# Strain attention: bands weighed every fourth slot, copied eight slots behind TensorE, the shift in six halves, the mask added by TensorE

**Profiler page.** The page is one execution under the profiler, slowest core; times in us unless marked ns, Lnnn a source line. Parts: engine busy times, 40 slices in busy tenths (PEclk is TensorE's granted clock), DMA queues, the critical chain, the costliest instruction groups (busy, mean ns, idle before and its releaser), DMA issues. The chain is left out here.

```text
span 5773.9 us, 98069 instructions
## 1 busy us (share of the span) xinstructions
PE 4272.9 (74%) x39193; PEld 2769.3 (48%) x39193; DVE 3154.0 (55%) x4751; ACT 2743.9 (48%) x4218; POOL 1970.4 (34%) x1513
## 2 busy tenths in 40 slices
PE   6897798799689668886665866766666665287668
PEld 3785597488389523334643722322222223165443
DVE  6446644744744357773222257777877775252442
ACT  5223422522422236564324478888878885162112
POOL 3332332432333142200405345555555553450000
PEclk9888888888888779997867987878878886587878
DMA  3000000000000122220111212121212122021000
GB/s 126 2 2 1 1 2 2 1 2 2 0 2 2 50 68 75 73 70 18 46 50 50 76 57 44 23 44 23 44 22 44 22 44 44 30 67 46 0 0 15
DMA packets 154488, 186.56 MB, mean 32 GB/s; under 512 B 79904, under 2 KB 120488, under 8 KB 150600
## 3 DMA queue, kind: packets, MB, share of 16 engines
q1 hardware_dynamic: 142440, 158.13, 10.7%
q0 software_dynamic: 11616, 22.39, 1.2%
HBM read 99.25 MB, written 83.04 MB: 32 GB/s over the span
## 5 line engine op out<-in xcount | busy, mean ns | idle before, releaser
L2172 ACT ACTIVATE strain_soft<-strain_soft,strain_pos 128x1024 f32<-128x1024 f32 x1024 | 1089.2, 1139 | 146.6 <-DVE strain_soft L1990 146.4
L1990 POOL TENSOR_TENSOR strain_soft<-strain_feats 128x1024 f32<-128x1024 f32 x384 | 827.5, 2163 | 651.6 <-PE strain_p_l L2110 637.6
L2110 PE MATMUL strain_p_l<-strain_soft,par_L 128*32 128x512 f32 x4096 | 639.0, 716 | 478.4 <-DVE strain_raw L2203 252.4
L1990 DVE TENSOR_TENSOR strain_soft<-strain_feats,strain_p_f 128x1024 f32<-128x1024 f32 x640 | 753.0, 1213 | 203.7 <-PE strain_p_l L2110 200.8
L2727 ACT ACTIVATE delta_ysb<-delta_ps 128x256 f32<-128x256 f32 (+1 forms) x384 | 146.9, 383 | 709.0 <-PE delta_ps L2514 617.8
L2110 PEld LDWEIGHTS strain_p_l<-strain_soft,par_L 128*32 128x32 f32 x4096 | 96.3, 119 | 794.1 <-ACT strain_soft L2172 399.8
L1433 ACT ACTIVATE heads_probs<-heads_p 128x512 f32<-128x512 f32 (+3 forms) x768 | 335.4, 489 | 297.2 <-PE heads_p L1331 248.8
L2449 POOL TENSOR_TENSOR delta_vT<-delta_vT,par_L0a 128x256 f32<-128x256 f32 x384 | 278.9, 741 | 485.7 <-DVE delta_tt L2808 219.9
L1472 DVE TENSOR_REDUCE heads_tops<-heads_p 128x2 f32<-128x1024 f32 (+3 forms) x384 | 351.4, 953 | 116.1 <-PE heads_p L1354 80.3
L2832 DVE SCALAR_TENSOR_TENSOR delta_acc<-delta_raw,par_L0a,delta_acc 128x1024 f32<-128x1024 f32 x216 | 366.9, 1721 | 26.0 <-ACT delta_acc L2675 20.8
L2425 POOL TENSOR_TENSOR delta_square<-delta_qkT 128x512 f32<-128x512 f32 x128 | 194.9, 1543 | 305.1 <-ACT delta_qkT L2663 305.1
(11 more groups left out here) (533 smaller groups left out, 8876.6 us busy)
## 6 DMA issues: line engine op xcount, KB each, us to landing
strain_band<-bands SPq DMA_DIRECT2D x16, 2048.0 KB, 7.7
heads_ring<-image SPq DMA_DIRECT2D x64, 256.0 KB, 3.9
bands<-strain_weight SPq DMA_DIRECT2D x32, 512.0 KB, 11.2
exp_got<-sent SPq DMA_DIRECT2D x97, 132.0 KB, 2.2
image<-heads_parts SPq DMA_DIRECT2D x48, 256.0 KB, 2.7
sent<-fill SPq DMA_DIRECT2D x26, 396.0 KB, 4.3
results<-heads_taken SPq DMA_DIRECT2D x32, 256.0 KB, 2.0
exp_home<-back SPq DMA_DIRECT2D x16, 512.0 KB, 3.8
```

Of the source, the lines that this page charges most:

```text
L1990: neng.tensor_tensor(soft[:, o % FOLD, :], feats[:, group % 2, order(o) + 1:order(o) + 1 + T], of, ALU.subtract).then_inc(sem, 1)
L2110: last = nc.tensor.matmul(p_l[quarter, m % 2, :], core.w("L2a_out")[:, at:at + 32], soft[:, 2 * pair + par, half * BLK:(half + 1) * BLK], ...
L2172: nc.scalar.activation(soft[:, o % FOLD, :], soft[:, o % FOLD, :], ACT.Gelu, bias=pos[:, order(o):order(o) + 1]).then_inc(gelu_s, 1)
```

**Old kernel.**

| | before |
|---|---|
| time, median of 3 runs | 5776.76 us (5764.89 to 5786.56) |
| profiled execution, its own time | 5775.72 us |
| its span | 5773.9 us |
| mean granted clock of TensorE | 0.818 |
| ACT busy in the whole span | 2743.9 us (48%) |
| Gelu of the slots, L2172, x1024 | 1089.2 us busy, 146.6 us idle before them |
| DVE subtractions, L1990, x640 | 753.0 us busy, mean 1213 ns |
| POOL subtractions, L1990, x384 | 827.5 us busy, mean 2163 ns |
| TensorE reductions, L2110, x4096 | 639.0 us busy |
| first and last Gelu of the part | start at 3375.1 and 4840.3 us |

**Reference program.**

```python
disp = (x @ W_disp.T).reshape(Bx, Tx, NH, BD).transpose(0, 2, 1, 3)
val = (x @ W_val.T).reshape(Bx, Tx, NH, HS).transpose(0, 2, 1, 3)
...
strain = disp_win - disp[:, :, :, None, :]
fused = strain @ strain_fused_w.T + strain_fused_b
bond_feats, damage_feats = (fused[..., :BD], fused[..., BD:])
pos_feat = rel_pos_emb[:delta] @ pos_proj_w.T
bond_logits = (gelu(bond_feats + pos_feat) @ bond_out_w.T)[..., 0]
damage = jax.nn.sigmoid((gelu(damage_feats) @ damage_out_w.T)[..., 0] + damage_out_b)
logits = bond_logits - damage * 10.0
cmask = jnp.arange(Tx)[:, None] - delta + 1 + jnp.arange(delta)[None, :] >= 0
logits = jnp.where(cmask, logits, -jnp.inf)
weights = jax.nn.softmax(logits, axis=-1)
val_win = jnp.pad(val, pad)[:, :, idx, :]
out = jnp.einsum('bhtw,bhtwd->bhtd', weights, val_win)
out = out.transpose(0, 2, 1, 3).reshape(Bx, Tx, Cx)
return out @ c_proj_w.T
```

**Change tried.** Bands are weighed at every fourth slot (53, 57, ..., counted from the group's first slot) instead of every second from slot 50. Every copy that VectorE makes from the PSUM tile p_t (values, bands, results) now stands exactly eight slots behind the TensorE step that filled it; one function, turns_at, gives the order to both engines. The shift is cut in two halves of the heads, three steps each, one step every second slot from slot 24 (before: three whole steps at 24, 26 and 28). The row sum is cut in two as well. The mask is no longer added by VectorE: TensorE adds it with one matmul of the identity onto the tile that turn_back has just written, once in every fold. ScalarE's copy of a fold's sums stands after slot 3 of the next fold instead of slot 1.

```diff
@@ -1931,7 +1931,9 @@
 FOLD = 8
 FOLDS = WIN // FOLD
 ALL = NB * GROUPS
-VALUE_AT, DAMAGE_AT, SHIFT_AT, TURN_AT, EXP_AT, SUM_AT, WEIGH_AT, BAND_AT, OUTPUT_AT = 8, 13, 24, 24, 33, 44, 50, 58, 76
+BANDS = 8
+VALUE_AT, DAMAGE_AT, SHIFT_AT, TURN_AT, EXP_AT, SUM_AT, WEIGH_AT, OUTPUT_AT = 11, 13, 24, 39, 33, 44, 53, 100
+AHEAD_BY = FOLD
 
 
 def strain_attention(core, scratch):
@@ -1973,15 +1975,23 @@
         def order(o):
             return o - o % FOLD + (o % 2) * 4 + o % FOLD // 2
 
+        def turns_at(group, o):
+
+            b, g = group // GROUPS, group % GROUPS
+            if g == GROUPS - 1 and b + 1 < NB and o in range(VALUE_AT, VALUE_AT + 16, 4):
+                yield "value", b + 1, (o - VALUE_AT) // 4
+            if g == 1 and b > 0 and o in range(TURN_AT, TURN_AT + 16, 4):
+                i = (o - TURN_AT) // 4
+                yield ("y" if i < 2 else "out"), b - 1, i % 2
+            for q, since in ((group - 2, o + WIN), (group - 1, o)):
+                if q >= 0 and since in range(WEIGH_AT, WEIGH_AT + 4 * BANDS + 1, 4):
+                    yield "band", q, (since - WEIGH_AT) // 4
+
         turns = [("value", 0, i) for i in range(4)]
-        for group in range(ALL + 1):
-            b, g = group // GROUPS, group % GROUPS
-            if g == 1 and b > 0:
-                turns += [("y", b - 1, i) for i in range(2)] + [("out", b - 1, i) for i in range(2)]
-            if g == GROUPS - 1 and b + 1 < NB:
-                turns += [("value", b + 1, i) for i in range(4)]
-            if group > 0:
-                turns += [("band", group - 1, i) for i in range(GH * QT // 4)]
+        for group in range(ALL):
+            for o in range(WIN):
+                turns += [turn for turn in turns_at(group, o) if turn[0] != "band" or turn[2] < BANDS]
+        turns += [("band", ALL - 2, i) for i in range((WIN - WEIGH_AT) // 4 + 1, BANDS)] + [("band", ALL - 1, i) for i in range(BANDS)]
         turns += [("y", NB - 1, i) for i in range(2)] + [("out", NB - 1, i) for i in range(2)]
         turn_at = {turn: n for n, turn in enumerate(turns)}
 
@@ -2046,9 +2056,12 @@
 
             def turn_back(m):
                 pe.wait_ge(rows_s, m + 1)
-                for t in range(4):
-                    last = nc.tensor.transpose(p_l[:, m % 2, t * P:(t + 1) * P], rows[:, t * P:(t + 1) * P], ident)
-                last.then_inc(back_s, 1)
+                for t in (1, 2, 3, 0):
+                    nc.tensor.transpose(p_l[:, m % 2, t * P:(t + 1) * P], rows[:, t * P:(t + 1) * P], ident)
+                fold = m % FOLDS
+                early = p_l[:, m % 2, 0:2 * GH * FOLD].rearrange("p (w k) -> p w k", k=2 * GH)[:, :, 0:GH]
+                nc.tensor.matmul(early, ident, core.w("L2a_mask")[:, fold * FOLD:(fold + 1) * FOLD].rearrange("p (w o) -> p w o", o=1)
+                                 .to_broadcast([P, FOLD, GH]), start=False, stop=True, skip_group_check=True).then_inc(back_s, 1)
 
             def values(b, i):
                 reach(pe, moved_s, turn_at[("value", b, i)])
@@ -2115,16 +2128,16 @@
                         turn_back(m - 1)
                     if o == 15 and group + 1 < ALL:
                         project(group + 1)
-                    if g == GROUPS - 1 and b + 1 < NB and (o - VALUE_AT) % 4 == 3 and VALUE_AT < o < VALUE_AT + 16:
-                        values(b + 1, (o - VALUE_AT) // 4)
-                    if g == 1 and b > 0 and (o - TURN_AT) % 4 == 3 and TURN_AT < o < TURN_AT + 16:
-                        results(b - 1, (o - TURN_AT) // 4)
-                    for q, since in ((group - 2, o + WIN), (group - 1, o)):
-                        if q >= 0 and WEIGH_AT <= since <= WEIGH_AT + 17:
-                            weigh(q, (since - WEIGH_AT) // 2)
-            for i in range((WIN - WEIGH_AT) // 2, GH * QT // 4 + 1):
+                    for what, q, i in turns_at(group, o):
+                        if what == "value":
+                            values(q, i)
+                        elif what == "band":
+                            weigh(q, i)
+                        else:
+                            results(q, i if what == "y" else i + 2)
+            turn_back(ALL * FOLDS - 1)
+            for i in range((WIN - WEIGH_AT) // 4 + 1, BANDS + 1):
                 weigh(ALL - 2, i)
-            turn_back(ALL * FOLDS - 1)
             for i in range(GH * QT // 4 + 1):
                 weigh(ALL - 1, i)
             for i in range(4):
@@ -2155,7 +2168,7 @@
                                      bias=half_bias[:, :], scale=0.5).then_inc(sig_s, 1)
 
             def exponential(group):
-                act.wait_ge(shift_s, group + 1)
+                act.wait_ge(shift_s, group * 2 + 2)
                 act.wait_ge(zeroed, 64)
                 reach(act, wrote, group * 32)
                 nc.scalar.activation(weight[:, :, :], raw[:, group % 2, 0:GH * QT, :], ACT.Exp).then_inc(exp_s, 1)
@@ -2171,7 +2184,7 @@
                     act.wait_ge(diff_p if mine else diff_v, group * (pool_share if mine else vec_share) + before + 1)
                     nc.scalar.activation(soft[:, o % FOLD, :], soft[:, o % FOLD, :], ACT.Gelu,
                                          bias=pos[:, order(o):order(o) + 1]).then_inc(gelu_s, 1)
-                    if o % FOLD == 1 and group + o > 1:
+                    if o % FOLD == 3 and group + o > 3:
                         collect_rows(group * FOLDS + o // FOLD - 1)
                     if group >= 1 and o == DAMAGE_AT:
                         damage(group - 1)
@@ -2203,33 +2216,32 @@
                     last = nc.vector.tensor_copy(to[:, half * 4:half * 4 + 4, :, :], of[:, half, :, :, :])
                 last.then_inc(raw_s, 1)
 
+            halves = [slice(0, GH * QT // 2), slice(GH * QT // 2, GH * QT)]
+
             def shifts(group, part):
-                bond, hurt = raw[:, group % 2, 0:GH * QT, :], raw[:, group % 2, GH * QT:, :]
-                if part == 0:
+                bond, hurt, n = raw[:, group % 2, 0:GH * QT, :], raw[:, group % 2, GH * QT:, :], halves[part % 2]
+                if part < 2:
 
 
                     dve.wait_ge(sig_s, group + 1)
-                    nc.vector.scalar_tensor_tensor(out=bond, in0=hurt, scalar=-5.0, in1=bond, op0=ALU.mult,
+                    nc.vector.scalar_tensor_tensor(out=bond[:, n, :], in0=hurt[:, n, :], scalar=-5.0, in1=bond[:, n, :], op0=ALU.mult,
                                                    op1=ALU.add).then_inc(chain_s, 1)
-                    dve.wait_ge(chain_s, group * 5 + 1)
-                    early = bond.rearrange("p (h t) w -> p h t w", t=QT)[:, :, 0, :]
-                    nc.vector.tensor_tensor(
-                        early, early, core.w("L2a_mask").rearrange("p (o w) -> p o w", o=1).to_broadcast([P, GH, WIN]),
-                        ALU.add).then_inc(chain_s, 1)
-                elif part == 1:
-                    dve.wait_ge(chain_s, group * 5 + 2)
-                    nc.vector.tensor_reduce(top[:, :], bond, AX_X, ALU.max).then_inc(chain_s, 1)
+                elif part < 4:
+                    dve.wait_ge(chain_s, group * 7 + part - 1)
+                    nc.vector.tensor_reduce(top[:, n], bond[:, n, :], AX_X, ALU.max).then_inc(chain_s, 1)
                 else:
-                    dve.wait_ge(chain_s, group * 5 + 3)
-                    nc.vector.tensor_tensor(bond, bond, top[:, :].rearrange("p (k o) -> p k o", o=1).to_broadcast([P, GH * QT, WIN]),
-                                            ALU.subtract).then_inc(shift_s, 1)
-
-            def sums(group):
+                    dve.wait_ge(chain_s, group * 7 + part - 1)
+                    nc.vector.tensor_tensor(bond[:, n, :], bond[:, n, :], top[:, n].rearrange("p (k o) -> p k o", o=1)
+                                            .to_broadcast([P, GH * QT // 2, WIN]), ALU.subtract).then_inc(shift_s, 1)
+
+            def sums(group, part):
+                n = halves[part]
                 dve.wait_ge(exp_s, group + 1)
-                nc.vector.tensor_reduce(total[:, :], weight[:, :, :], AX_X, ALU.add).then_inc(chain_s, 1)
-                dve.wait_ge(chain_s, group * 5 + 4)
-                reach(dve, y_s, group * 2)
-                nc.vector.reciprocal(inv[:, :], total[:, :]).then_inc(chain_s, 1)
+                nc.vector.tensor_reduce(total[:, n], weight[:, n, :], AX_X, ALU.add).then_inc(chain_s, 1)
+                if part == 1:
+                    dve.wait_ge(chain_s, group * 7 + 6)
+                    reach(dve, y_s, group * 2)
+                    nc.vector.reciprocal(inv[:, :], total[:, :]).then_inc(chain_s, 1)
 
             def bands(group, i):
                 reach(dve, pv_s, group * 8 + i - 1)
@@ -2239,7 +2251,7 @@
             def outputs(group):
                 g = group % GROUPS
                 dve.wait_ge(pv_s, group * 8 + 8)
-                dve.wait_ge(chain_s, group * 5 + 5)
+                dve.wait_ge(chain_s, group * 7 + 7)
                 if g == 0 and group > 0:
```

(43 more changed lines are left out.)

**Outcome.** Run time went down by 3.5%.

The changed kernel takes 5572.74 us (median of four runs, 5562.09 to 5576.64), 203 us less than the kernel before (5776.2 us). The ratio is 0.9645, with a 95% interval of 0.9622 to 0.9669. The profiled execution spans 5560.3 us, and the mean clock granted to TensorE is 0.84 (before 0.818).

A forecast was written before the change was run, and what follows sets the result against it. ScalarE, busy 987.5 of 1184 us, nearly sets the pace, so only its 195.3 us of waits can be won. Shift 50, row copy 45 and copies 25 sum to 120 us: 5655 us expected, range 5590 to 5735.

The forecast's parts named there:

- What bounds the part: In the steady stretch of 1184 us ScalarE is busy 987.5 us; the change can win only from its 195.3 us waiting.
- The step that failed: ScalarE's 195.3 us of waits shared by place: shift 77 us, row copy 59.2, other 59 mostly values, bands and results.
- The schedule term: Bands, values and results through p_t: copies eight slots behind should win 25 of the other 59 us.
- The shift term: Shift on VectorE, without the mask and in halves with subtractions between: 50 of 77 us of ScalarE's waits won.
- The row copy term: ScalarE's row copy gets two more slots before it must wait for TensorE's sums: 45 of 59.2 us won.
- The mask matmuls on TensorE: The eight mask matmuls TensorE gets in each group fall into time in which it is idle.
- The way to the slower side: TensorE's band steps stall if VectorE's lead is below four slots: 192 us, about 5850 us; slower by over 0.5%: 0.06.

**Why the gain was larger than predicted.**

The direction was right, but 5572.74 us lies below the range of 5590 to 5735 us: the prediction counted on 120 us, and 203 us came.

**The main cause.** VectorE copies what TensorE puts into the one PSUM tile p_t. Before the change these copies stood two slots behind TensorE for values and results, and bands passed through the tile every second slot. Since VectorE normally works up to eight slots ahead, it stopped at each such copy (97.5 us of waits for values and results in the trace before, 49.6 + 32.7 + 15.2), fed ScalarE nothing meanwhile, and lost its lead. With the new schedule of these copies, and the shift, the mask and the row copy as before, the Gelu stretch (from the first Gelu of strain attention to the last) fell from 1465.2 to 1332.8 us, 132.4 of the 189.3 us that the whole change wins there. With the copies put back close and dense in the changed kernel, it rose from 1275.9 to 1422.8 us: 54.7 us for the dense bands and then 92.2 us for the close copies, where VectorE waited 101.7 us in 24 copies. Close copies beside bands at every fourth slot were not run, so the two sizes hold in this order. In the kernel before itself the close copies show with less: from one exponential to the next, the nine periods that hold them took 62 us more in all than the average of the five others, 89.1 us, would make. Those five are slow too, against 79.0 to 81.9 us in the changed kernel; there the dense bands, the shift and the row copy cost. Neither kernel exchanges the schedule purely: in both, TensorE's steps for results stand 12 slots later than before the change, the row sum is in halves, and a group's result is written later. None of these was measured alone.

**What bounds the part** was right: ScalarE's own work was left alone, and only its waits could be won. Within the Gelu stretch they were 211.7 us; the prediction took the 195.3 us of its steady stretch (12.5 of the 16 groups) as if that were all. ScalarE still waits 31.7 us, so 85% went, where the prediction gave 120 of 195.3, 61%.

**The step that failed** is the sharing out of these waits by the place where they stood: 77 us to the shift, 59.2 to the row copy and only the other 59 us to bands, values and results, "25" of them to be won. With the new schedule alone, the shift and the mask untouched, ScalarE's waits for subtractions fell from 146.4 to 29.6 us, though more than half of them had been put down to the shift; a wait of ScalarE stands where the lead runs out, which can be later than where it was lost. The schedule term was thus sized at 25 us and measured 132.4 us alone. The waits that give it away, VectorE's 97.5 us for copies of values and results, were not in the sum at all. Only the waits for TensorE's sums stayed where the prediction had them: 65.3 us before, 56.6 us with the new schedule alone.

**The shift term** was 50 of the 120 us. Put back whole and with the mask on VectorE it costs 36.4 us of the stretch, so the size was fair. But the halves, which the prediction explained it by as much as by the mask, are worth 6.9 us, and the mask 29.5 us.

**The row copy term**, for ScalarE copying a fold's sums two slots later, was 45 us. It is worth 1.1 us beside the new shift and 20.5 us beside the shift as it was before. There the later copy took 48.5 us off the waits for sums (56.6 to 8.1) and put 29.6 us on those for subtractions (29.6 to 59.2). The pieces add along one path, 6.9 for the halves, 29.5 for the mask, 20.5 for the rows and 132.4 for the schedule, which makes 189.3 us; taken alone from the other end, the shift, mask and rows together won 1465.2 - 1422.8 = 42.4 us. So 14.5 us are won only by both together.

**The mask matmuls on TensorE** fell into its idle time, as predicted: 42.9 us of them over the part, and ScalarE waits 1.6 us for TensorE's sums.

**The way to the slower side** was that TensorE's band steps would wait for copies now eight slots behind. In the changed kernel it did not come about: waits of the bands' transposes were 22.0 us, and 79.4 us for their weight loads, before, and are 0.4 and 9.7 us between 3370 and 4660 us after, since VectorE keeps the four slots of lead that they need. But the way is there: with the shift whole and the mask on VectorE put back, TensorE stood 37.0 us in 11 waits of up to 3.4 us before the last small matmuls of a group's bands, for the copy that stands behind the shift's first step in VectorE's queue. This may be a part of what the new shift saves.

**Left open:** how much of the gain comes through TensorE's clock. The granted clock in the Gelu stretch rose from 0.82 to 0.90. With the shift whole and the mask on VectorE put back, eight reduction matmuls took 1.06 us while TensorE was kept busy and 1.94 us after it had stood for 3.42 us:

```profile
3884.41 1.06 PE L2120 MATMUL strain_p_l<-strain_soft,par_L 128*32 128x512 f32 x8
...
3888.90 1.38 PE L2090 MATMUL strain_p_o<-strain_value,strain_band_t 128*128 128x16 f32 x8 [3.42 <-DVE strain_band_t L2249]
...
3890.20 1.94 PE L2120 MATMUL strain_p_l<-strain_soft,par_L 128*32 128x512 f32 x8
```

The granted clock was 1.00 (2.4 GHz) in the first and 0.50 (1.2 GHz) in the last. A serial round trip thus becomes longer just where TensorE has stood still. The Trainium skill (TensorE: Matmul & The Clock Gate, "Part 1: The HAM clock gate") says that the chip sets this clock by how busy TensorE has been; the higher clock beside shorter stands fits that. No run held the clock fixed, so this share was not separated.

**What to carry to other kernels.**

Where a fast engine runs ahead through a ring, put every step in which it takes something from a later engine about as far back in its queue as the ring is long; here two slots and eight were measured in a ring of eight, and nothing between. A step placed closer costs about what the leading engine waits there (101.7 us of waits, 92.2 us of time), 3.8 us for a copy that itself takes 0.69 us, and the waits of the engine that sets the pace may stand elsewhere. So don't price waits by where that engine has them: look for the place upstream where the leading engine itself stopped, and sum those. That sum is a measure and not a promise, as other waits can hide in it: beside 97.5 us of such waits before, the periods with these copies took only 62 us longer.

**What the runs showed of the hardware.**

Adding the mask, 256 elements in each partition, takes VectorE 0.43 us when GpSimd is still and 2.1 us in the steady stretch. Both are VectorE's rows, the first from the end of the part in the kernel before, the others from the kernel with the whole shift and VectorE's mask put back, with GpSimd's row beside them:

```profile
4856.94 0.43 DVE L2216 TENSOR_TENSOR strain_raw<-strain_raw,par_L 128x256 f32<-128x256 f32 x1
```

```profile
3882.69 2.29 DVE L2222 SCALAR_TENSOR_TENSOR strain_raw<-strain_raw 128x2048 f32<-128x2048 f32 x1
...
3883.97 4.99 POOL L2000 TENSOR_TENSOR strain_soft<-strain_feats 128x1024 f32<-128x1024 f32 x2 [3.50 <-PE strain_p_l L2120]
...
3885.01 2.10 DVE L2226 TENSOR_TENSOR strain_raw<-strain_raw,par_L 128x256 f32<-128x256 f32 x1
```

The first step of the shift started before GpSimd here and took 2.29 us. In the kernel before, at 3934.20 us, GpSimd had started before it, and it took 3.91 us:

```profile
3933.96 8.50 POOL L1990 TENSOR_TENSOR strain_soft<-strain_feats 128x1024 f32<-128x1024 f32 x3 [3.09 <-PE strain_p_l L2110]
```

The slots' subtractions, which read one input from PSUM, keep their 1.21 us in both cases. The Trainium skill (SBUF — State Buffer, "SBUF: two separate sides") says that a VectorE instruction with two inputs in SBUF and a GpSimd instruction that reads SBUF hold one port pair by turns, each for its whole length, and the first to start goes first. The trace agrees: a short VectorE instruction takes about as long as GpSimd's subtraction, 2.00 us at 3871.01 us in the same kernel. By this reading, moving 0.43 us of VectorE's work to TensorE could win 1.8 us a group, and the halves of the shift's subtraction, 1024 elements with two inputs from SBUF, still take 2.17 and 2.23 us in the changed kernel. It also touches the main cause: the first step of the shift took 3.91 us in 9 of 16 groups before, and with the new schedule alone in one, 51.5 and 38.2 us over all. So some of the schedule's gain may be that this step now mostly starts ahead of GpSimd's subtraction; how much of the 132.4 us was not separated.
